# Unread bf16 products on TensorE in front of the sparse tails and the second norms

**Profile.** The page is one execution under the profiler, slowest core; times in us unless marked ns, Lnnn a source line. Parts: engine busy times, 40 slices in busy tenths (PEclk is TensorE's granted clock), DMA queues, the critical chain, the costliest instruction groups (busy, mean ns, idle before and its releaser), DMA issues.

```text
span 536.3 us, 7740 instructions
## 1 busy us (share of the span) xinstructions
PE 425.5 (79%) x2202; PEld 306.6 (57%) x2206; DVE 312.2 (58%) x882; ACT 266.8 (50%) x458; POOL 122.0 (23%) x173
## 2 busy tenths in 40 slices
PE   0769899899796469875878898975996588999980
PEld 0547466475565469754535554644994365667760
DVE  3544577777787845565466677773456742344324
ACT  2125376566556525451458888755455113545530
POOL 5500100010000000100234454322020023666430
PEclk9999999798988557957898999997595789999996
DMA  7940000000000000010000101100001031122104
GB/s 181 346 134 1 1 0 1 0 0 0 0 1 0 0 1 1 0 42 0 20 26 24 41 31 34 27 15 17 0 1 39 1 84 35 41 62 62 35 25 123
DMA packets 21724, 19.44 MB, mean 36 GB/s; under 512 B 6088, under 2 KB 17008, under 8 KB 21696
## 3 DMA queue, kind: packets, MB, share of 16 engines
q1 hardware_dynamic: 17472, 12.41, 7.8%
q0 software_dynamic: 3168, 6.16, 4.6%
q10 hardware_dynamic: 1056, 0.52, 0.4%
HBM read 13.96 MB, written 5.11 MB: 36 GB/s over the span
## 4 chain that ended last, share of the span: by engine, by line
PE 41%; DVE 22%; issue 15%; ACT 8%; DVEq 1%; DMA 1%; ACTq 0%; POOL 0%; SPq 0%; POOLq 0%
PE pb L1145 32%; ACT early L489 6%; PE pb L1239 5%; DVE early L806 3%; DVE el L1073 3%; DVE early L794 2%; PE pb L1389 2%; DVE k L801 2%; DVE kmove L784 1%; DVE kneg L786 1%; DVE el L1041 1%; PE pb L1319 1%; DVE x_sb L1013 1%; ACT silu L590 1%; DVE early L845 1%
## 5 line engine op out<-in xcount | busy, mean ns | idle before, releaser
L1145 PE MATMUL pb<-w,et 128*128 x184 | 88.8, 606 | 1.2 <-ACT et L582 1.2
L489 ACT ACTIVATE early<-s_all,kneg 128x1024 bf16<-128x1024 f32 (+1 forms) x64 | 73.6, 1149 | 16.9 <-DVE kneg L786 16.5
L388 POOL DMA_INDIRECT et<-rows_scratch,rows_from x46 | 44.9, 976 | 127.4 <-DVE rows_to L1026 80.4
L1145 PE MATMUL pb<-qk,qs 128*128 128x512 f32 x128 | 65.4, 659 | 9.6 <-ACT el L471 8.7
L1145 PEld LDWEIGHTS pb<-v,et 128*128 128x128 f32 x512 | 70.9, 222 | 0.1
L1145 PEld LDWEIGHTS pb<-w,el 128*128 128x128 f32 x368 | 47.0, 194 | 41.4 <-issue 41.4
L1145 PE MATMUL pb<-v,et 128*128 128x33 f32 x512 | 70.6, 298 | 0.0
L1073 DVE TENSOR_TENSOR el<-silu,pb 128x512 f32<-128x512 f32 x46 | 31.4, 682 | 65.5 <-ACT silu L590 65.5
L1145 PE MATMUL pb<-w,el 128*128 x368 | 51.6, 284 | 13.9 <-ACT el L595 8.4
L395 POOL DMA_INDIRECT y_scratch<-et,rows_to x46 | 45.2, 982 | 54.8 <-DVE et L1081 49.0
L1239 PE MATMUL pb<-ident,el 128*128 128x128 f32 x256 | 40.8, 315 | 11.3 <-issue 5.0
(11 more groups left out here) (229 smaller groups left out, 650.2 us busy)
## 6 DMA issues: line engine op xcount, KB each, us to landing
w<-in_L_ffn_w_e_dram SPq DMA_DIRECT2D x2, 2048.0 KB, 11.3
x_sb<-y_scratch SPq DMA_DIRECT2D x16, 128.0 KB, 2.6
x_sb<-in_L_attn_x_dram SPq DMA_DIRECT2D x2, 512.0 KB, 6.6
rows_scratch<-x_sb SPq DMA_DIRECT2D x4, 256.0 KB, 2.3
out_dram<-x SPq DMA_DIRECT2D x8, 128.0 KB, 2.0
et<-rows_scratch,rows_from POOLq DMA_INDIRECT x46, 2.6
y_scratch<-et,rows_to POOLq DMA_INDIRECT x46, 2.3
silu<-in_L_ffn_w_s_dram SPq DMA_DIRECT2D x2, 256.0 KB, 3.8
```

What stands on the lines that cost most here:

```text
L388: pool.indirect_dma_start(out=rows_in[:, n % 4, :], out_offset=None, in_=rows_d[b], in_offset=bass.IndirectOffsetOnAxis(ap=rows_from[:, b, ...
L489: act.activation(ajunk, s_all[:, t, :], ACT.Sign, bias=col(kneg, t * 4 + r), accum_out=col(kcount, t) if r == 3 else ksum[:]).then_inc(q[" ...
L1145: return pe.matmul(out, lhsT, rhs, start=start, stop=stop)
```

**Old kernel.**

- median of 3 runs: 538.16 us (532.55 to 545.26)
- profiled execution: 538.2 us, span 536.3 us
- mean granted clock: 0.879
- busy, share of the span: PE 79%, PEld 57%, DVE 58%, ACT 50%, POOL 23%
- chain that ended last: PE 41%, DVE 22%, issue 15%, ACT 8%
- PE idle before `rows_found` of the first batch: 9.9 us (for DVE L817)
- PE idle before the first transpose of the first tail: 3.1 us (for DVE L910)
- PE idle before the first transpose of the second tail: 5.0 us (issue)
- PE idle before the second norm's transposes: 3.0 us in each batch (for DVE L958)

**Computes.**

```python
scores = jnp.einsum('bsh,bth->bst', q, k) * scale          # sparse head
k_sparse = max(1, int(seq_len * 0.1))                      # 102 of 1024
kth = jax.lax.top_k(scores, k_sparse)[0][..., -1:]
probs = jax.nn.softmax(jnp.where(scores >= kth, scores, NEG_INF), axis=-1)
sparse_out = probs @ v
...
x = x + ga * (concatenate([local_out, sparse_out, mem_out, pred_out]) @ warboss_w + warboss_b)
h = _layernorm(x) * (1 + cb) + sb                          # second norm
x = x + gb * (0.5 * shared_experts(h) + 0.5 * routed_experts(h))   # top 2 of 8
```

**Change tried.** A helper issues n products of weights that are always there into a PSUM bank that nobody reads at that time. Three waits go before the loop over the batches, so that the first products follow the write of their inputs (`s_lo`), the local head's last exponentials (`b_el`) and VectorE's last masked copy of the first batch's threshold search (`k_y`). Then 14 products (20 for the second batch) stand before `rows_found`, and 8 between `sparse_tail` and `second_norm`. Each has 128x128 weights and 512 columns, in bf16.

```diff
+            def keep_busy(n):
+
+                for _ in range(n):
+                    product(bank_of(0), w13sb[:, 0, 0, 0:P], w13sb[:, 0, 0, :])
+
             def rows_found(b):
...
+            pe.wait_ge(q["s_lo"], 1)
+            pe.wait_ge(q["b_el"], TT + 2)
+            pe.wait_ge(q["k_y"], NT)
             for b in range(B):
+                keep_busy(14 + 6 * b)
                 rows_found(b)
                 if b > 0:
                     pe.wait_ge(q["r_y"], RT * b)
                 sparse_tail(b)
+                keep_busy(8)
                 second_norm(b)
                 pe.wait_ge(q["h_lo"], NG * (b + 1))
                 pe.wait_ge(q["g_sub"], b + 1)
```

**Outcome.** Run time went up by 0.68%.

| | before | changed |
|---|---|---|
| median of 20 runs | 536.93 us (532.33 to 545.26) | 539.45 us (532.59 to 540.54) |
| profiled execution, span | 538.2, 536.3 us | 537.95, 536.1 us |
| mean granted clock | 0.879 | 0.903 |

Ratio changed to before 1.0068, 95% interval 1.0039 to 1.0097: slower by 0.7%. The clock of the profiled execution is higher and its span is the same.

What follows compares the result with a forecast made beforehand. TensorE was taken to bound the kernel around the change, at its lower clock of 1.2 GHz. 538.2 - 6 (first tail) - 4 (second tail) - 3 (second norms) = 525, put at 526 us for possible clock losses; range 517 to 538.

Steps and rivals of the forecast that it cites:

- What bounds the tails: Around the change, both tails: TensorE bounds itself at its lower clock, 1.2 GHz, passing some 21 matmuls in 4 us, not 38.
- The second tail, -6 and +2: Second tail: a held clock gains 6 us, the 20 products start the transposes 2 us late; net gain 4 us.
- the end at 542: Strongest way to a slower end: clock falls in both gaps before the transposes, tails stay slow, only delays remain: 542 us.
- The first tail, -6, with a delay near zero: First tail: 14 products end near 190, flag product due at 189.91; if the clock survives 3.2 us, 6 us gained.
- The second norms, -3 together: Before each second norm: 8 products fill idle PE; a raised clock shortens logits and first shared products, about 1.5 us each.
- Nothing is given back behind the tails: Shared and routed experts: the sum 538.2 - 6 - 4 - 3 holds no term for time lost there.
- the 12 us that I counted: Both tails: 6 us gained in each from the raised clock, before the second tail's 2 us delay.
- the 13 us of my sum: Whole kernel: gains of 6 us first tail, 4 second tail, 3 second norms, from 538.2 to 525 us.

**Why the prediction was wrong.**

I forecast 526 us, faster; it became 539.45, slower by 0.7%. Two steps failed: the 6 us that the 20 products were to save in the second tail, and the time behind the tails and norms, which the sum left as it was. The main cause of the slower median is the 20 products in front of the second tail. They stand ahead of the flag product, which VectorE needs for its branch and its first mask, in a queue that runs in order. The flag product came at 366.77 with its input there at 362.9, and the first transpose 7.30 us after the last routed product, where it was 5.64. With that the transposes lay where the clock fell behind their start, at 371.1, and stayed at 1.2 GHz to 384.8: 33.1 us for the tail. The changed kernel with these 20 alone taken out has the same stages up to there within 0.2 us, a second tail of 28.3 us, and a median of 531.6 us, 7.8 less than the changed kernel; by the ratios to the kernel before run beside each, 0.9956 and 1.0068, it is 1.1%, or 6 us, less. The means of all executions, none left out, say the same: 539.0 against 536.5 for the changed kernel, 533.5 against 536.1 without the 20. With the 20 kept and put behind the flag product it took 532.2 us, ratio 0.9938, its second tail 27.0.

Step by step:

- **What bounds the tails** (TensorE, at 1.2 GHz): right. 21 matmuls pass in 4 us at 1.2 GHz and 38 or 39 at 2.4 GHz in both kernels, and a tail takes 33.1 to 34.1 us with 13.6 to 15.6 us of it at 1.2 GHz, 27.0 to 28.4 with at most 3.5.
- **The second tail, -6 and +2** (clock held, delay paid): here the sum broke. The delay was 1.66 us, near the 2 that I took; the gain was 0.6 us in place of 6. The clock was up ahead of the products and stayed up through them, then PE had nothing for 2.9 us, the wait for flag, branch and mask, and 1.3 us after its end the clock fell. I named this gap as the risk, gave it the end at 542, and took the other case as the likely one; the range even stopped at 538. The trace of the kernel before did not support that. Each of the seven idle stretches of 2 us or more that TensorE had there at 2.4 GHz between matmuls had a fall in it or less than 1 us behind it. Two of them, with falls at 171.2 and 283.9:

```profile
171.40 1.94 PE L1239 MATMUL pb<-ident,el 128*128 128x128 f32 x8 [3.24 <-ACT et L478]
...
283.63 1.88 PE L1145 MATMUL pb<-w,el 128*128 x8 [2.86 <-ACT el L595]
```

  (A slip without effect: 20 products at 0.21 us are 4.2 us and not 4.3; where all 20 were recorded they took 4.5.)
- **The first tail, -6, with a delay near zero**: the size came out (28.25 for 33.72, 5.5 us), in another way. The 14 products ran at 1.2 GHz nearly to their end, so the flag product was 1.5 us late, and the first transpose came at 193.78 where it was 193.17. The clock that they raised at 190.2 was lost in the gap at 193.7, and it was the transposes that brought it back at 197.1. With only these 14 in the kernel, the profiled execution kept the clock through the gap and lost it at 197.8, and the tail took 30.8 us. With nothing in front of it the first tail took 28.4 us in another kernel's trace. No run thus ties the 5.5 us to the 14 products.
- **The second norms, -3 together**: right in size, 9.69 to 8.15 and 9.69 to 8.14 us. Of each 1.5 us, 1.0 was gone by the end of the shared experts (34.42 to 35.39, 34.09 to 35.13). With only these products the time was 535.7 us, ratio 0.9988 (0.9944 to 1.0031).
- **Nothing is given back behind the tails** (the sum took this without saying so): wrong. The first batch's routed experts took 96.95 us in place of 94.08, the second's 76.53 in place of 74.83. Their first products now fell at 1.2 GHz; in the first batch the clock was low again from 279.0 to 285.8, where it had been low from 283.9 to 287.3. The timeline of PE, first in the kernel before, then in the changed one:

```profile
271.00 1.98 PE L1145 MATMUL pb<-w,et 128*128 x4 [0.59 <-ACT et L582]
```

```profile
265.57 3.54 PE L1145 MATMUL pb<-w,et 128*128 x4 [0.59 <-ACT et L582]
```

  Four matmuls of one line took 3.54 us in place of 1.98. This is not what made the median slower: the kernel without the 20 has the same 96.97 and 76.47 us, and its median is 7.8 us lower. But it is as large a part of the missing gain as the second tail. Why the clock falls where it does in the experts is not shown.
- **One profiled execution taken for the kernel**: the trace of before, at 538.2 us, had both tails at 1.2 GHz for nearly half their length. 7 of its 20 executions took 532.3 to 533.0 us. A profile with nothing in front of either tail showed them at 28.4 and 29.7 us, the clock raised by their own work. Part of the 12 us that I counted was thus already there in part of the executions. I had three times of before, 532.55, 538.16 and 545.26, and read the spread as noise.

In the trace of the changed kernel it adds up: +0.6 to the first transpose, -5.5 and -0.6 in the tails, -1.5 and -1.6 in the norms, +1.0 and +1.0 shared, +2.9 and +1.7 routed, +1.7 before the second tail, +0.1 at the end: -0.2 us. Against the 13 us of my sum 12.8 are missing: 5.1 in the second tail with its delay, 6.6 in the shared and routed experts, 1.1 in the first tail with its delay, and nothing in the norms.

What stays open: which executions fall into which group, and how much each part moves the groups. The changed kernel's trace is of an execution at 537.95 us; of the ten at 540.0 to 540.5 there is none. With the 20 alone nine executions took 528.7 to 535.5 us and three 549, of which there is no trace either. That the 20 alone cost nothing in the mean (536.8 us, 537.0 for the kernel before beside it) and all parts together are slower is measured; that it goes by where the transposes lie against the clock's changes is shown by the profiled executions alone, not by the times of the others. The Trainium skill says in "TensorE: Matmul & The Clock Gate", section "What's actually happening", that what watches the engine's activity runs free and does not start with the kernel, so that one kernel shows different numbers of slow matmuls from run to run. No kernel here has two traces, so no run shows this directly. The groups of times fit it, and so do traces of different kernels: with nothing before the second tail the clock rose 4.4 us after its first transpose in one kernel (365.56 to 370.0) and 15.5 us after it in another (370.72 to 386.3).

**What to carry to other kernels.**

Work that is there only for TensorE's clock does not belong ahead of something that another engine waits for: 20 products ahead of a tiny flag product cost 1.66 us and the fast tail, and the same 20 behind it cost nothing and gave a median 7.3 us lower. But measure against leaving the work out too: without the 20 the median was 531.6 us, as low as with them in the better place (532.2). Before counting a gain in clock, look at several executions: where the times lie in groups, a single trace shows one of them, and the change may only move executions from group to group. Add up all stages behind the change as well, since the changed kernel lost 6.6 us there, with its clock low in other places.

**What the runs showed of the hardware.**

- A busy PE does not by itself bring the clock back. From 372 to 380 us in the changed kernel PE was busy for all of the time and stayed at 1.2 GHz; that work is products of 33 columns, transposes and weight loads. Products of 512 columns brought it back at 190.2, 5.2 us after the first that was recorded, and 3.3 us of transposes alone did so at 197.1.
- A clock that is up can fall in such work with no long gap just ahead of it: at 373.7 us with 12 products right in front of the tail, and at 197.8 us with the 14 alone. PE had paused for 0.5 us at most in the 4 us before each.
- Idle gaps of about 3 us had both ends: the clock survived 3.06 us with the 14 alone, and fell at the end of 3.06 us (at 193.7) with all of the change in.
